# The first microseconds of a mixture-of-experts kernel: the input's first half in four parts on two queues, its second half turned inside the first tile

**Trace summary.** How to read it: one execution, slowest core, us unless ns; L and a number is a source line. 1 busy time by engine, 2 the same in 40 slices (tenths; PEclk the granted TensorE clock), 3 DMA queues, 4 the chain that set the end, 5 groups by cost and what they waited for, 6 DMA issues and landing times.

```text
span 432.5 us, 6496 instructions
## 1 busy us (share of the span) xinstructions
PE 426.4 (99%) x2008; PEld 354.4 (82%) x2008; DVE 358.8 (83%) x614; ACT 296.9 (69%) x530; POOL 11.6 (3%) x22
## 2 busy tenths in 40 slices
PE   7999999999999999999999999999999999999997
PEld 4888888888888888888888787888888888889897
DVE  4977889989998999879889888989899885668963
ACT  5556777676878777777777978688787866574350
POOL 3700000000000000000000000000000000000000
PEclk8999999999999999999999999999999999999999
DMA  7510761202211121112112021621211000014202
GB/s 248 155 49 24 146 195 48 75 26 57 66 50 48 49 75 43 54 50 66 34 49 74 30 60 58 124 86 49 73 39 36 3 0 0 2 48 87 75 0 99
DMA packets 43361, 27.57 MB, mean 64 GB/s; under 512 B 19808, under 2 KB 42592, under 8 KB 43328
## 3 DMA queue, kind: packets, MB, share of 16 engines
q1 hardware_dynamic: 42528, 26.36, 21.7%
q0 software_dynamic: 512, 0.66, 0.6%
q10 hardware_dynamic: 288, 0.14, 0.1%
HBM read 25.05 MB, written 2.10 MB: 63 GB/s over the span
## 4 chain that ended last, share of the span: by engine, by line
PE 96%; DMA 1%; ACT 1%; SPq 0%; issue 0%; DVE 0%; ACTq 0%
PE turn L1082 64%; PE acc L1082 31%; DMA xo<-in_x_dram 1%; PE acc L1225 1%; ACT L518 1%; PE acc L1267 0%; ACT turn L582 0%; ACT h_hi L573 0%; SPq L332 0%; SPq L338 0%; DVE xo L1027 0%; ACT rexp L515 0%; PE acc L1182 0%; PE turn L1182 0%; ACT nav L511 0%
## 5 line engine op out<-in xcount | busy, mean ns | idle before, releaser
L1082 PE MATMUL turn<-xT_hi,w_lo 128*128 128x512 f32 (+1 forms) x372 | 142.7, 384 | 0.2 <-ACT turn L582 0.2
L1082 PE MATMUL turn<-xT_lo,w_hi 128*128 128x512 f32 (+1 forms) x372 | 141.9, 381 | 0.0
L1082 PE MATMUL turn<-xT_hi,w_hi 128*128 128x512 f32 (+1 forms) x372 | 141.6, 381 | 0.0
L573 ACT ACTIVATE h_hi<-h 128x512 fp32r<-128x512 f32 x96 | 60.3, 628 | 44.7 <-DVE h L790 44.6
L800 DVE TENSOR_TENSOR h_lo<-h,h_hi 128x512 fp32r<-128x512 f32 x96 | 67.5, 704 | 19.2 <-ACT h_hi L573 17.4
L1082 PEld LDWEIGHTS turn<-xT_hi,w_lo 128*128 128x128 f32 x372 | 70.3, 189 | 15.0 <-ACT turn L582 1.4
L1082 PEld LDWEIGHTS turn<-xT_hi,w_hi 128*128 128x128 f32 x372 | 70.2, 189 | 13.5
L1082 PEld LDWEIGHTS turn<-xT_lo,w_hi 128*128 128x128 f32 x372 | 70.3, 189 | 12.9
L1082 PE MATMUL acc<-h_hi,w_lo 128*128 128x512 f32 x192 | 75.0, 390 | 0.0
L1082 PE MATMUL acc<-h_hi,w_hi 128*128 128x512 f32 x192 | 74.7, 389 | 0.0
L1082 PE MATMUL acc<-h_lo,w_hi 128*128 128x512 f32 x192 | 74.7, 389 | 0.0
(11 more groups left out here) (146 smaller groups left out, 458.5 us busy)
## 6 DMA issues: line engine op xcount, KB each, us to landing
w_raw<-n_L_cond_skill_gate_dram SPq DMA_DIRECT2D x16, 256.0 KB, 3.0
w_raw<-in_L_cond_skill_up_dram SPq DMA_DIRECT2D x16, 256.0 KB, 2.9
w_raw<-n_L_cond_skill_down_dram SPq DMA_DIRECT2D x16, 256.0 KB, 2.8
xo<-in_x_dram SPq DMA_DIRECT2D x4, 512.0 KB, 5.5
w_raw<-_L_cond_shared_gate_dram SPq DMA_DIRECT2D x8, 256.0 KB, 3.4
w_raw<-in_L_cond_shared_up_dram SPq DMA_DIRECT2D x8, 256.0 KB, 3.1
w_raw<-_L_cond_shared_down_dram SPq DMA_DIRECT2D x8, 256.0 KB, 2.8
out_dram<-xo SPq DMA_DIRECT2D x7, 256.0 KB, 2.1
```

The lines of the kernel that those rows point to most:

```text
L573: sc.activation(h_hi[:, m % RING, :], h32[:, m % 2, :], ACT.Copy).then_inc(h_hi_done, 1)
L1082: ins = pe.matmul(o, l, r, start=start and i == 0, stop=stop and i == len(passes) - 1, skip_group_check=True)
```

**Old kernel.**

- median of three runs: 436.67 us (434.1 to 436.83)
- time of the profiled execution: 434.44 us
- span of the profile: 432.5 us
- TensorE, matmuls: 426.4 us busy, 99% of the span
- TensorE, weight loads: 354.4 us, 82%
- VectorE: 358.8 us, 83%
- ScalarE: 296.9 us, 69%
- GpSimd: 11.6 us, 3%
- share of TensorE in the chain that ended last: 96%

**Reference program.**

```python
def _gemma_mlp(x, gate_w, up_w, down_w):
    g = jnp.einsum('bsh,hi->bsi', x, gate_w)
    u = jnp.einsum('bsh,hi->bsi', x, up_w)
    return jnp.einsum('bsi,ih->bsh', jax.nn.gelu(g, approximate=True) * u, down_w)
...
w, sel = jax.lax.top_k(rw, TOP_K)          # two experts for each sample
...
out, _ = jax.lax.scan(step, jnp.zeros_like(x), (skill_gate, skill_up, skill_down, dense_w.T))
out = out + _gemma_mlp(x, shared_gate, shared_up, shared_down)
...
h = jax.nn.gelu(jnp.einsum('bsh,bhf->bsf', hidden_states, w1) + b1[sel][:, None, :], approximate=False)
reasoned = jnp.einsum('bsf,bfh->bsh', h, w2) + b2[sel][:, None, :]
out = reasoned @ Wo + bo
return hidden_states + 0.3 * out
```

**Patch.** The half t = 1 of x is loaded in four parts of 128 tokens, two by SyncE's queue and two by ScalarE's. The gate and up weights of the first chunk are loaded, rounded and split block by block (128 columns), block 0's first. TensorE turns each part of x as it lands, and runs three products of zeros after that. ScalarE rounds one block of the turned half, VectorE the other. The first tile has a function of its own: four of gate's matmuls, then the turns of the half t = 0, then gate's last two, then up. The down weights of the first chunk, the kept copy of x and two of its sums come after the first tile's h on VectorE and gelu on ScalarE; the first down product and the clearing of acc come one tile later.

```diff
+        def load_x_tile(eng, i):
+            eng.dma_start(xo[:, 0, TH + i, :], x_v[0, :, TH + i, :]).then_inc(x_tile_loaded[i], 16)
...
+        TILE_ORDER = (1, 0, 3, 2)
...
+        def block_of_first(w, piece, i):
+            return w[:, 0, {"g": 0, "u": 2}[piece]:{"g": 2, "u": 4}[piece], i * P:(i + 1) * P]
...
-            load_x(0, 1)
-            for c in range(CHUNKS):
+            load_first("g", shared_gate, 0, first_loaded["g"])
+            for i in (0, 2):
+                load_x_tile(sp, i)
+            load_first("u", shared_up, 0, first_loaded["u"])
+            load_x(0, 0)
+            load_first("g", shared_gate, 1, w_loaded[0][0])
+            load_first("u", shared_up, 1, w_loaded[0][1])
+            sp.dma_start(w_raw[:, 0, 4:6, :], shared_down[0:CW, :].rearrange("(k p) n -> p k n", p=P)
+                         ).then_inc(w_loaded[0][2], 16)
+            for c in range(1, CHUNKS):
                 load_shared(0, c)
...
             sc.dma_start(logit[:, :, :], cond_8.partition_broadcast(P)).then_inc(cond_loaded, 16)
+            for i in (1, 3):
+                load_x_tile(sc, i)
...
-            x_hi(1)
-            sc.sem_inc(hi_done["g"], 1)
-            hi(0, "u")
-            x_hi(0)
-            sc.wait_ge(x_split, KH)
-            sc.activation(x01, acc[:, 1, 0, :], ACT.Copy).then_inc(x01_kept, 1)
-            hi(0, "d")
+            sc.wait_ge(x_transposed, 1)
+            sc.activation(xT_hi[0][:, 2, :], acc[:, 1, 0, :], ACT.Copy).then_inc(x_hi_done, 1)
+            hi_block("u", 0, first_loaded["u"], first_hi_done["u"])
+            for piece in ("g", "u"):
+                hi_block(piece, 1, w_loaded[0][("g", "u").index(piece)], hi_done[piece])
+            for k in range(KH):
+                sc.wait_ge(x_transposed, KH + k + 1)
+                sc.activation(xT_hi[0][:, k, :], acc[:, 0, k, :], ACT.Copy).then_inc(x0_hi_done, 1)
             for n, (i, t) in enumerate(HEAD_TILES):
                 tile_gelu(i, t)
+                if n == 0:
+                    sc.wait_ge(x_split, KH)
+                    sc.activation(x01, acc[:, 1, 0, :], ACT.Copy).then_inc(x01_kept, 1)
+                    hi(0, "d")
...
-            ve.wait_ge(w_loaded[0][0], 16)
-            ve.tensor_copy(split_part(w_hi, 0, "g"), raw_part(0, "g")).then_inc(first_hi_done, 1)
-            ve.wait_ge(first_hi_done, 1)
-            lo(0, "g")
+            ve.wait_ge(first_loaded["g"], 16)
+            ve.tensor_copy(block_of_first(w_hi, "g", 0), block_of_first(w_raw, "g", 0)).then_inc(first_hi_done["g"], 1)
+            lo_block("g", 0, first_hi_done["g"], first_split["g"])
+            ve.wait_ge(x_transposed, KH)
+            ve.tensor_copy(xT_hi[0][:, 3, :], acc[:, 1, 1, :]).then_inc(x11_hi_done, 1)
             x_lo(1)
-            lo(0, "u")
+            lo_block("u", 0, first_hi_done["u"], first_split["u"])
+            for piece in ("g", "u"):
+                lo_block(piece, 1, hi_done[piece], split[piece])
             x_lo(0)
-            lo(0, "d")
-            x_sums(0)
-            x_sums(1)
             ve.wait_ge(route_dve, B + 1)
             for n, (i, t) in enumerate(HEAD_TILES):
                 tile_product(i, t)
                 if n == 0:
+                    lo(0, "d")
+                    x_sums(0)
+                    x_sums(1)
+                    continue
+                if n == 1:
                     x_sums(2)
                     x_sums(3)
-                elif n < 4:
+                    h_rest(0, 0, *HEAD_TILES[0])
+                if n < 4:
                     lo(1, ("g", "u", "d")[n - 1])
...
             def turn_x(t):
-                pe.wait_ge(x_loaded[t], 16)
-                for k in range(KH):
-                    for i in range(TH):
+                if t == 0:
+                    pe.wait_ge(x_loaded[t], 16)
+                for n, i in enumerate(TILE_ORDER):
+                    if t:
+                        pe.wait_ge(x_tile_loaded[i], 16)
+                    for k in range(KH):
                         last = pe.transpose(acc[:, t, k, i * P:(i + 1) * P],
                                             xo[:, 0, t * TH + i, k * P:(k + 1) * P], ident[:, :])
-                    last.then_inc(x_transposed, 1)
+                        if n == TH - 1:
+                            last.then_inc(x_transposed, 1)
+
+            def idle_product(n):
+
+                for _ in range(n):
+                    pe.matmul(turn[:, HEAD_BANKS[1][1], 0:CW], zeros[:, 0:P], zeros[:, 0:CW], start=True, stop=True,
+                              skip_group_check=True)
+
+            def first_tile():
+
+                for part, bank, piece, done in ((G0, HEAD_BANKS[0][0], "g", gate_done), (PR3, HEAD_BANKS[0][1], "u", up_done)):
+                    o = turn[:, bank, :]
+                    terms = [w_term(0, part + k, 0, 2 + k) for k in range(KH)]
+                    pe.wait_ge(first_hi_done[piece], 1)
+                    if piece == "g":
+                        pe.wait_ge(first_split[piece], 1)
+                        for k, (wh, wl, xh, xl) in enumerate(terms):
+                            pe.wait_ge((x_hi_done, x11_hi_done)[k], 1)
+                            pe.matmul(o, wh, xh, start=k == 0, stop=False, skip_group_check=True)
+                            pe.matmul(o, wl, xh, start=False, stop=False, skip_group_check=True)
+                        turn_x(0)
+                        for k, (wh, wl, xh, xl) in enumerate(terms):
+                            pe.wait_ge(x_split, k + 1)
+                            last = pe.matmul(o, wh, xl, start=False, stop=k == KH - 1, skip_group_check=True)
+                    else:
+                        for k, (wh, wl, xh, xl) in enumerate(terms):
+                            pe.matmul(o, wh, xh, start=k == 0, stop=False, skip_group_check=True)
+                            pe.matmul(o, wh, xl, start=False, stop=False, skip_group_check=True)
+                        pe.wait_ge(first_split[piece], 1)
+                        for k, (wh, wl, xh, xl) in enumerate(terms):
+                            last = pe.matmul(o, wl, xh, start=False, stop=k == KH - 1, skip_group_check=True)
+                    last.then_inc(done, 1)
...
             turn_x(1)
-            turn_x(0)
+            idle_product(3)
             waiting = []
             for n, (i, t) in enumerate(HEAD_TILES):
-                if n in (0, 2):
-                    pe.wait_ge(x_split, KH * (n // 2 + 1))
-                tile(i, t)
-                if n == 2:
+                if n == 0:
+                    first_tile()
+                else:
+                    if n == 2:
+                        pe.wait_ge(x_split, 2 * KH)
+                    tile(i, t)
+                if n == 3:
                     pe.wait_ge(x_summed, 4)
                     clear(1)
                     clear(0)
                 waiting.append((0, 0, i, t))
-                if 2 <= n < len(HEAD_TILES) - 1:
+                if n >= 3:
                     down(waiting.pop(0))
```

More of the change, by code:

```diff
@@ L223, in adaln_moe_ffn @@
         x_loaded = [sem(f"x_loaded{t}") for t in range(2)]
+        x_tile_loaded = [sem(f"x_tile_loaded{i}") for i in range(TH)]
+        first_loaded = {p: sem(f"first_loaded_{p}") for p in ("g", "u")}
+        first_split = {p: sem(f"first_split_{p}") for p in ("g", "u")}
         x_transposed = sem("x_transposed")
         x_hi_done = sem("x_hi_done")
+        x11_hi_done = sem("x11_hi_done")
+        x0_hi_done = sem("x0_hi_done")
         x_split = sem("x_split")
@@ L239, in adaln_moe_ffn @@
         split = {p: sem(f"split_{p}") for p in ("g", "u", "d", "rs", "nr")}
-        first_hi_done = sem("first_hi_done")
+        first_hi_done = {p: sem(f"first_hi_done_{p}") for p in ("g", "u")}
         gate_done = sem("gate_done")
@@ L333, in load_chunk, with load_first @@
                                  src.rearrange("(k p) n -> p k n", p=P)).then_inc(w_loaded[s][i], 16)
-                    if C == 0 and i == 0:
-                        load_x(0, 0)
+            def load_first(piece, src, i, loaded):
+                sp.dma_start(block_of_first(w_raw, piece, i),
+                             src[:, i * P:(i + 1) * P].rearrange("(k p) n -> p k n", p=P)).then_inc(loaded, 16)
             def load_x(b, t):
@@ L452, in prepare @@
                     hi(C, "d")
-            def x_hi(t):
-                for k in range(KH):
-                    sc.wait_ge(x_transposed, 2 * (1 - t) + k + 1)
-                    sc.activation(xT_hi[0][:, 2 * t + k, :], acc[:, t, k, :], ACT.Copy).then_inc(x_hi_done, 1)
             def xs_hi(n):
@@ L609, in _, with hi_block @@
             load_table(ACT.Gelu_apprx_tanh, 4)
-            x_hi(1)
-            sc.sem_inc(hi_done["g"], 1)
-            hi(0, "u")
-            x_hi(0)
-            sc.wait_ge(x_split, KH)
-            sc.activation(x01, acc[:, 1, 0, :], ACT.Copy).then_inc(x01_kept, 1)
-            hi(0, "d")
+            def hi_block(piece, i, loaded, done):
```

(36 more changed lines are left out.)

**Forecast.** TensorE was taken as the bound, busy 426.4 of 432.5 us. First product 2.15 us earlier, less turns of 1.06 to 1.37, plus up to 1.22 from the clock: likeliest gain 1.8 us, so 434.7 us, range 432.2 to 436.6.

**Outcome.** Faster: a run takes 0.82% less time than it did.

The changed kernel takes 432.31 us (432.24 to 432.74, four executions), the kernel before 436.73 us (434.1 to 436.83, four executions): a ratio of 0.9918, 95% interval 0.9896 to 0.9941. Three of these four executions of before lie at 436.7 to 436.8 us. The fourth took 434.1 us and the profiled one 434.44 us, like most of the later ones: measured again beside the experiments, the kernel before had a median of 434.45 us (28 executions, 433.07 to 436.52) on one chip and 434.33 us (19 executions, 432.94 to 435.14) on another. So the gain is 4.4 us by the first measurement, and about 2 us by the profiles and by the later medians of before.

What follows compares the result with a forecast made beforehand.

Steps and rivals of the forecast that it cites:

- Start of the first product: Head of the kernel, before tile 0: first product at about 7.1 us instead of 9.26, 2.15 us earlier.
- Turns inside tile 0: First tile: the eight turns of x's second half now fall inside it and cost back 1.06 to 1.37 us.
- The clock: Tile 0: with TensorE's gaps filled by parts and three idle products, the clock stays up, saving up to 1.22 us.
- The other side: Tiles 0 to 5: VectorE's added work (about 2 us) delays h, tiles 3 to 5 wait; about 438 us; no separate chance.

**Why the prediction was right, and where its sum was off.**

The forecast of 434.7 us (432.2 to 436.6), within 1% of the time before, holds at 432.31 us, 0.1 us inside the lower end of the range. It was the sum of an earlier first product, less the turns now made inside tile 0, and of TensorE's clock no longer falling: 0.8 to 2.3 us together, taken off a time near 436.7 us. The two profiles differ by 2.1 us, inside that sum; the first medians differ by 4.4 us, outside it. So the mechanism holds, and that the time still lies in the range is in part luck: the range was wide enough for a base that was some 2 us off.

**Main cause.** Of the 2.1 us between the two profiles (span 432.5 and 430.4 us), 1.4 us are TensorE's clock in the head, and this is shown. In the profiled execution before, it fell to half during the turns of x's second half and stood there until tile 0 was half done. Another execution of the same kernel, with x landing within 0.05 us of the same times but its first products 0.23 us apart instead of 0.43, had a span of 431.1 us and took 433.01 us. The remaining 0.7 us (431.1 to 430.4) are the earlier start of tile 1, the second one (11.34 us against 11.83 in that execution, 0.5 us), and 0.2 us behind it, where one wait of TensorE for ScalarE near 40 us is gone. Two experiments agree. Without the warm-up (the eight products of zeros that TensorE runs before x lands) and the three products of zeros behind the turns, the first four products and the turns inside tile 0 ran at the lower clock: the new order took 434.68 us, 2.4 us more than the changed kernel, and led the old order without warm-up (434.76 us) by 0.1 us. So the earlier start is worth little while the clock is low. And the old order with nothing added but products of zeros in its gaps took 433.45 us, against 434.45 us measured beside it.

**Start of the first product: forecast 7.1 us, measured 7.63 us.** The parts of x's first half were taken to have landed by 6.1 us, to be turned 0.27 us later and rounded in 0.54 us; that adds up to 6.9 us, so 0.2 us of the 7.1 stand without a reason. The landing was right: the last four turns began at 5.95 us after a wait of 0.35 us for x. But four turns were left and not two, and they went at the lower clock, 0.22 us apart; the rounding started at 6.89 us. It took 0.60 us on ScalarE and 0.69 us on VectorE.

**Turns inside tile 0: forecast 1.06 to 1.37 us, measured 0.8 to 1.0 us.** At the upper clock the eight took 1.03 us, 0.79 us from their start to the next product's. They also cover the landing of x's second half, at about 8.4 us: with them put back ahead of the first product, and products of zeros in the wait, the kernel took 433.03 us, 0.7 us more than the changed kernel.

**The clock: forecast up to 1.22 us, measured 1.4 us.** The mechanism was named and its price nearly right. But the reason given, that parts and three products of zeros fill the gaps, is only half borne out: without the three products the kernel took 432.54 us and its products were 0.23 us apart all the same. With the first half in one transfer instead of four, TensorE stood 0.73 us between warm-up and turns instead of 0.12, its first products went at the lower clock too, and the time was 433.31 us. So of the two it is the parts that seem to matter. That it is the shorter gap which brings the clock up earlier is argued from one profile of each, and executions of the kernel before with equal gaps differ in their clock.

**The other side, h late behind more of VectorE's work: did not come.** After tile 1's start the profile lists 0.2 us of waiting for TensorE in all, as before.

**The step that was off is the starting point of the sum.** The gain of 1.8 us was taken from a median near 436.7 us. The profile whose rows made the sum was of an execution of 434.44 us, and 434.44 - 1.8 is 432.6 us. Executions at 436.7 us were not a fair base for rows of another: measured 47 times more beside the experiments, the kernel before had medians of 434.45 and 434.33 us.

**What stays open.** None of the executions at 436 us and above was profiled, so the 2.3 us by which the first measurement exceeds the profiles are not accounted for. Of the 47 later executions four took over 436 us; their mean granted clock is given as 1.000 three times and 0.992 once (0.996 in the profile before), which does not settle whether the clock was the cause. One execution at 435.51 us had a span 2.4 us longer than the shortest one of its kernel: 1.3 us of that lay ahead of tile 1, with the clock, and most of the rest in a gap of 0.88 us in TensorE's work at 404.9 us, for which the profile names no cause. The changed kernel has only one profile, so that its clock is up in every execution is read from its narrow spread alone: its 4 executions and the 7 of the variant without products of zeros stayed within 432.24 to 432.74 us.

**What to carry to other kernels.**

At the head of a TensorE-bound kernel read the distance between products before the order of the work: 0.43 us instead of 0.23 was worth 1.4 us here, and the earlier start about 0.5 us with the clock up and 0.1 us without the warm-up. Try the first operand in parts, so that TensorE goes on from its warm-up without a long gap (1.0 us here against one transfer), and put work whose data land later behind products that can already run. Take the base of a forecast from the execution that the rows come from, and ask for several executions when the gain is smaller than their spread.

**What the runs showed of the hardware.**

- The same gaps did not always cost the clock. With waits of 0.96 to 1.19 us before the first turns and 1.05 to 1.07 us before the second ones, the products behind them were 0.43 us apart in two executions (span 432.5 and 433.5 us) and 0.23 us apart in a third (431.1 us). In a fourth (432.1 us) the turns of both halves went at the lower clock, and the products at the upper one. The Trainium skill's page "TensorE: Matmul & The Clock Gate", in its Part 1, says that the number of products at the low clock varies between executions of one kernel; these four agree (five intervals of 0.42 us or more in tile 0 in one, three in another, none in two).
- A granted clock of 1.00 in the head is not proof of the upper level. In that fourth execution the ninth microsecond is given as 1.00, while eight turns took 1.97 us there, against 1.09 us in the execution that had the upper level. The changed kernel's first eight turns, 0.22 us apart, stand under 1.00 as well. The distance between instructions decides.
- The warm-up as such bought little in the old order: without it the kernel took 434.76 us against 434.33 us measured beside it. Without it the clock rose within tile 0 (products 0.23 us apart from 10.48 us on), and with it, in the profile before, it was up early and down again when tile 0 came.
- In four parts of 128 KB, two on each queue, x's first half let the turns begin at 4.91 us; as one transfer of 512 KB behind the same 128 KB of weights they began at 5.52 us. The changed kernel's second half lands some 0.5 us later than before (GpSimd, which waits for it, issued its load at 8.66 instead of 8.14 us), and the change wins in spite of that.
